# Second-layer attention and routing of a two-layer kernel: reordered last step, passes moved between engines, one-number routing lists

### What is the reference?

```python
# layer 0, experts: each of 8 experts takes its top 513 tokens of each batch
gate_vals, sel_idx = jax.lax.top_k(scores_t, capacity)
x = x + gb * scatter_add(gated)
# layer 1, attention: causal, linear (no softmax), q/k/v each a two-layer gelu MLP
scores = jnp.einsum('bid,bjd->bij', q, k) / scale * tril
out = layernorm(scores @ v) * ln_w + ln_b
x = x + ga * out
# layer 1, experts: each token goes to the one expert of its largest score
feats = layernorm(x) * (1 + cb) + sb
expert = jnp.argmax(feats @ centroids.T, axis=1)
alpha = sigmoid(jnp.sum(feats * centroids[expert], axis=-1))
y = feats + relu((layernorm(feats) * gamma + beta) @ W1.T + b1) @ W2.T + b2   # of that expert
x = x + gb * (alpha * y + (1 - alpha) * feats)
```

### Which lines change?

- The second layer's small weights are loaded once the first layer's last weights are split. The first tiles of X are read back without waiting for the last run (it holds tokens of the second batch alone), and their statistics are taken before the last block's output.
- The bias add of the attention's norm and the two passes that add the features move from GpSimd to VectorE. The modulation of the turned X and the bias of q move from VectorE to ScalarE.
- In step 7 the attention goes ahead of the features of group 6, whose parts are put between its tiles.
- Choosing each token's expert is done by step, for four tiles. The tanh for alpha goes into an added column of the feature rows, is gathered with them, and the gates are made block by block.
- The routing lists hold one fp16 number for each slot and batch, in place of six bf16 numbers for each slot; the product with the one-hot matrix is on VectorE instead of GpSimd, and the counts use bf16 matmuls.

```diff
...
-        feat_dram = nc.dram_tensor("feat_dram", [B * N, C], f32).ap()
+        feat_dram = nc.dram_tensor("feat_dram", [B * N, C + 1], f32).ap()
...
-        slot_gate1 = sb("slot_gate1", [P, B, NB1])
+        batch_half = sb("batch_half", [P, B, NB1])
+        gate_now = sb("gate_now", [P, OB, B])
...
+        RUNS = JB * E
+        assert (JB - 1) * RN >= CAP
...
-            sp.wait_ge(f_made, NB0 * E)
+            sp.wait_ge(w_lo_made, 4 * E)
...
-            for u in range(2):
-                sp.wait_ge(scattered[u], 16 * JB * E * JB // 2)
             for n, (g0, g1) in enumerate(PARTS):
+                if n == 0:
+                    sp.wait_ge(scattered[0], 16 * JB * RUNS // 2)
+                    sp.wait_ge(scattered[1], 16 * JB * (RUNS // 2 - 1))
+                if g0 == GB:
+                    sp.wait_ge(scattered[1], 16 * JB * RUNS // 2)
                 sp.dma_start(X[:, g0 * GT:g1 * GT], acc_v[:, g0 * GT:g1 * GT]).then_inc(x_back[n], 16)
+            sp.wait_ge(f_made, NB0 * E)
...
-                sp.wait_ge(xn_made, GT * (norms(g)[2] + 1))
-                sp.dma_start(feat_v[:, bass.ds((g - 1) * GT, GT)], feat_n[:]).then_inc(feat_stored, 16)
                 sp.wait_ge(fg_step, 2 * g)
                 sp.dma_start(out_v[:, bass.ds((g - 1) * GT, GT)], X[:, bass.ds((g - 1) * GT, GT)]).then_inc(base_stored, 16)
+                sp.wait_ge(xn_made, GT * (norms(g)[2] + 1))
+                sp.wait_ge(tanh_made, g)
+                sp.dma_start(feat_v[:, bass.ds((g - 1) * GT, GT)], feat_n[:]).then_inc(feat_stored, 16)
...
+                    if blk == E * NB0 - 1:
+                        reciprocal_root(pool, NL0 + 1)
...
-            def add_ln_bias(g, n, b):
-
-                pool.wait_ge(xn_made, GT * (n + 1))
-                nc.gpsimd.tensor_tensor(x_of(g), x_of(g), all_tiles(l1_row(b, 1)), ALU.add).then_inc(lnb_added, 1)
...
-                    h = g - 1
-                    pool.wait_ge(xn_made, GT * (n_x + 1))
-                    nc.gpsimd.tensor_tensor(feat_gb[:], feat[:], all_tiles(l1_row(h // GB, 4)), ALU.mult).then_inc(fg_step, 1)
-                    pool.wait_ge(fg_step, 2 * h + 1)
-                    reciprocal_root(pool, n_f + 1)
-                    nc.gpsimd.tensor_tensor(x_of(h), x_of(h), feat_gb[:], ALU.add).then_inc(fg_step, 1)
...
-            with pool.Fori(0, T // CT // 2) as i:
-                for u in range(2):
-                    c = 2 * i + u
-                    pool.wait_ge(block_hot, c + 1)
-                    pool.wait_ge(pack_ready, c + 1)
-                    nc.gpsimd.tensor_tensor(hot_pay1[:, u], hot_block[:, u].rearrange("p t (h o) -> p t h o", o=1).to_broadcast([P, CT, NB1, NP1]),
-                                            pay1[:, bass.ds(c * CT, CT)].rearrange("p t (o n) -> p t o n", o=1).to_broadcast([P, CT, NB1, NP1]),
-                                            ALU.mult).then_inc(pay_hot, 1)
...
+                    act.wait_ge(q2_ready, K * g + m + 1)
+                    nc.scalar.activation(aqT[:, s, m], bank[m][:], ACT.Identity, bias=a_bias[:, 3, m:m + 1], scale=Q_SCALE).then_inc(q2_made, 1)
...
+            def modulate_x(g, b):
+                for k in range(K):
+                    act.wait_ge(aT_ready, K * g + k + 1)
+                    nc.scalar.activation(aT[:, k], bank[k][:], ACT.Identity, scale=mod_col[:, 1, 1, k, bass.ds(b, 1)],
+                                         bias=mod_col[:, 1, 0, k, bass.ds(b, 1)]).then_inc(aT_made, 1)
...
+                if norms(g)[1] is not None:
+                    modulate_x(g + 2, (g + 2) // GB)
+                if not (isinstance(g, int) and g == 0):
+                    act.wait_ge(s_step, 5 * (g - 1) + 1)
+                    if not (isinstance(g, int) and g == 1):
+                        act.wait_ge(feat_stored, 16 * (g - 1))
+                    nc.scalar.activation(feat_n[:, :, C], best[:], ACT.Tanh, scale=0.5).then_inc(tanh_made, 1)
...
+                            if last and n_last(s, j):
+                                next_layer_rows()
+                                dve.wait_ge(x_back[0], 16)
+                                ln_stats(tiles_of(0), NL0)
...
+            def add_ln_bias(g):
+
+                nc.vector.tensor_tensor(x_of(g), x_of(g), all_tiles(g, 1), ALU.add).then_inc(lnb_added, 1)
...
+                alone = isinstance(g, int) and g == G - 1
+
+                def features():
                     sb_row = l1_row(h // GB, 3).rearrange("p b c -> p (b c)")
                     scaled_norm(tiles_of(h), feat_tiles, h // GB, 2, [sb_row] * GT, feat_tiles, n_x, 2 * g - 1, (fg_step, 2 * h))
-                if ahead:
-                    q_done(g + 1, 1 - u)
+
+                def add_features():
+                    nc.vector.tensor_tensor(feat_gb[:], feat[:], all_tiles(h, 4), ALU.mult).then_inc(fg_step, 1)
+                    dve.wait_ge(fg_step, 2 * h + 1)
+                    nc.vector.tensor_tensor(x_of(h), x_of(h), feat_gb[:], ALU.add).then_inc(fg_step, 1)
+
+                def feat_done():
+                    ln_apply(feat_tiles, [feat_n[:, j, 0:C] for j in range(GT)], n_f, before=(feat_stored, 16 * h))
+
+                if n_x is not None and not alone:
+                    ln_stats(tiles_of(h), n_x)
+                    features()
...
                     if isinstance(g, int) and g < 2:
                         dve.wait_ge(x_back[2 + g], 16)
-                    layer_norm(tiles_of(g + 2), xa_tiles, n_next)
+                    ln_stats(tiles_of(g + 2), n_next)
+                if n_x is not None and not alone:
+                    add_features()
                 if ahead:
                     v_done(g + 1, 1 - u)
-                if n_x is not None:
-                    layer_norm(feat_tiles, [feat_n[:, j] for j in range(GT)], n_f, before=(feat_stored, 16 * h))
+                if n_next is not None:
+                    ln_apply(tiles_of(g + 2), xa_tiles, n_next, before=(aT_ready, K * (g + 2)))
+                    add_ln_bias(g + 2)
+                if n_x is not None and not alone:
+                    ln_stats(feat_tiles, n_f)
...
+                        nc.vector.tensor_reduce(best[:], logit_h, AX.X, ALU.max).then_inc(s_step, 1)
+                        dve.wait_ge(s_step, 5 * h + 1)
+                        nc.vector.tensor_tensor(tie[:], logit_h, best[:].rearrange("p (t o) -> p t o", o=1).to_broadcast([P, GT, E]), ALU.is_equal).then_inc(s_step, 1)
+
+                        dve.wait_ge(s_step, 5 * h + 2)
+                        nc.vector.tensor_tensor(tie[:], tie[:], weight_e[:].rearrange("p (o e) -> p o e", o=1).to_broadcast([P, GT, E]), ALU.mult).then_inc(s_step, 1)
+                        dve.wait_ge(s_step, 5 * h + 3)
+                        nc.vector.tensor_reduce(top_rank[:], tie[:], AX.X, ALU.max).then_inc(s_step, 1)
+                        dve.wait_ge(s_step, 5 * h + 4)
+                        nc.vector.tensor_tensor(hot[:, bass.ds(h * GT, GT)], tie[:], top_rank[:].rearrange("p (t o) -> p t o", o=1).to_broadcast([P, GT, E]),
+                                                ALU.is_equal).then_inc(s_step, 1)
...
-                    if j == 0:
+                    if j == 0 and not alone:
                         logits_done()
                     dve.wait_ge(kvs_ready, GT * g + j + 1)
                     dve.wait_ge(state_made, 5 * g + 1 + j)
                     nc.vector.tensor_tensor(state[:, (j + 1) % 2], bank[5][:].rearrange("p (k c) -> p k c", k=K), state[:, j % 2], ALU.add).then_inc(state_made, 1)
-                    if j == 1 and n_next is not None:
-                        modulate_x(g + 2, (g + 2) // GB)
+                    if alone:
+                        if j == 0:
+                            ln_stats(tiles_of(h), n_x)
+                        elif j == 1:
+                            features()
+                        elif j == 2:
+                            ln_stats(feat_tiles, n_f)
+                        else:
+                            feat_done()
+                            add_features()
+                    elif j == 0 and n_x is not None:
+                        feat_done()
...
+                if alone:
+                    logits_done()
...
+            dve.wait_ge(s_step, HOTS + 1)
+            dve.wait_ge(feat_stored, 16 * G)
...
-                    for hot_of, iota, n, of, done in ((hot_block, iota_block, NB1, block_of, block_hot), (hot_row, iota_row, P, row_of, row_hot)):
-                        nc.vector.tensor_tensor(hot_of[:, u], iota[:].rearrange("p (o h) -> p o h", o=1).to_broadcast([P, CT, n]),
-                                                of[:, bass.ds(c * CT, CT)].rearrange("p (t o) -> p t o", o=1).to_broadcast([P, CT, n]),
-                                                ALU.is_equal).then_inc(done, 1)
...
+            def over_tiles(hot_of, iota, n, of, c):
+                return nc.vector.tensor_tensor(hot_of[:, c % 2], iota[:].rearrange("p (o h) -> p o h", o=1).to_broadcast([P, CT, n]),
```

(184 more changed lines are left out.)

208 lines of the change are left out of this document (60 added, 148 removed).

### Where does the old version spend its time?

How to read it: one execution, slowest core, us unless ns; L and a number is a source line. 1 busy time by engine, 2 the same in 40 slices (tenths; PEclk the granted TensorE clock), 3 DMA queues, 4 the chain that set the end, 5 groups by cost and what they waited for, 6 DMA issues and landing times.

```text
span 1566.7 us, 23487 instructions
## 1 busy us (share of the span) xinstructions
PE 1324.6 (85%) x7698; PEld 1102.3 (70%) x7699; DVE 930.3 (59%) x2447; ACT 523.1 (33%) x1015; POOL 514.1 (33%) x370
## 2 busy tenths in 40 slices
PE   8988898524399999999994998888896269999997
PEld 4566457314399999999994465665565269999996
DVE  3476557789766665766664177767766833333332
ACT  2322232110055546546541211111110045555553
POOL 1001000106755555655542022222222433333332
PEclk9998899665589999999997998999997579999998
DMA  6003001400034424443326400000000431212220
GB/s 225 1 1 108 1 0 50 140 0 0 15 95 98 94 42 99 93 96 68 72 28 182 206 0 27 28 27 27 27 28 27 187 107 32 38 30 35 38 31 11
DMA packets 81084, 94.55 MB, mean 60 GB/s; under 512 B 24608, under 2 KB 72240, under 8 KB 78720
## 3 DMA queue, kind: packets, MB, share of 16 engines
q1 hardware_dynamic: 43584, 67.49, 12.3%
q0 software_dynamic: 37440, 26.30, 10.5%
HBM read 64.22 MB, written 30.29 MB: 60 GB/s over the span
## 4 chain that ended last, share of the span: by engine, by line
PE 54%; issue 29%; DVE 10%; POOL 4%; DMA 1%; DVEq 0%; SPq 0%; POOLq 0%; ACT 0%
PE bank L1631 12%; PE bank L1804 9%; PE bank L1646 9%; PE bank L1827 9%; PE bank L1651 4%; PE bank L1680 3%; DVE hot_lo L1091 2%; DVE count_out L1008 1%; PE bank L1759 1%; POOL rstd L467 1%; PE bank L1763 1%; PE bank L1613 1%; PE bank L1684 1%; DVE stat L854 1%; PE bank L1689 1%
## 5 line engine op out<-in xcount | busy, mean ns | idle before, releaser
L467 POOL TENSOR_TENSOR rstd<-var_eps,half 128x4 f32<-128x4 f32 x48 | 52.2, 1087 | 546.9 <-DVE var_eps L865 546.9
L544 POOL DMA_INDIRECT acc_dram<-y_out,slot_tok x72 | 146.6, 2036 | 74.2 <-DVE y_out L1173 54.2
L729 ACT ACTIVATE hid_hi<-bank,b_now 128x342 fp32r<-128x342 f32 x192 | 105.3, 548 | 182.2 <-PE bank L1631 182.2
L1154 DVE TENSOR_TENSOR hid_lo<-hid,hid_hi 128x342 fp32r<-128x342 f32 x192 | 98.1, 516 | 84.9 <-ACT hid L733 83.9
L1804 PE MATMUL bank<-oT,w_now 128*128 128x128 f32 x1248 | 147.8, 277 | 0.0
L1804 PEld LDWEIGHTS bank<-oT,w_now 128*128 128x128 f32 x1248 | 144.7, 194 | 0.1
L1646 PE MATMUL bank<-w_hi,hid_hi 128*114 128x256 f32 x576 | 141.0, 284 | 0.0
L1827 PE MATMUL bank<-e_w,o_midT 128*128 x624 | 141.0, 379 | 0.0
L1646 PE MATMUL bank<-w_lo,hid_hi 128*114 128x256 f32 x576 | 139.3, 280 | 0.0
L1631 PE MATMUL bank<-pT_hi,w_hi 128*128 128x342 f32 x384 | 125.7, 327 | 2.9 <-DVE pT_lo L1126 2.9
L788 ACT ACTIVATE o_midT<-bank,o_b 128x128 f32<-128x128 f32 x312 | 85.2, 383 | 128.5 <-DVE o_b L1393 123.3
(11 more groups left out here) (305 smaller groups left out, 2682.1 us busy)
## 6 DMA issues: line engine op xcount, KB each, us to landing
w_raw<-L_ffn_w_in SPq DMA_DIRECT2D x16, 1024.0 KB, 7.4
e_w<-ew_in SPq DMA_DIRECT2D x16, 1024.0 KB, 15.0
norm_dram<-xn SPq DMA_DIRECT2D x8, 512.0 KB, 3.0
acc_dram<-X SPq DMA_DIRECT2D x8, 512.0 KB, 3.8
feat_dram<-feat_n SPq DMA_DIRECT2D x8, 512.0 KB, 3.0
y_dram<-X SPq DMA_DIRECT2D x8, 512.0 KB, 3.9
X<-L_attn_x_in SPq DMA_DIRECT2D x1, 2048.0 KB, 17.0
X<-acc_dram SPq DMA_DIRECT2D x1, 2048.0 KB, 14.0
```

The lines of the kernel that those rows point to most:

```text
L544: nc.gpsimd.indirect_dma_start(out=acc_dram, out_offset=bass.IndirectOffsetOnAxis(ap=slot_tok[0:RB, blk // NB0, blk % NB0:blk % NB0 + 1], ...
L729: nc.scalar.activation(hid_hi[:, m], bank[2 + m % 4][:, 0:RN], ACT.Gelu, bias=b1_now[:, v, m:m + 1]).then_inc(hid_hi_made, 1)
L1154: nc.vector.tensor_tensor(hid_lo[:, m], hid[:, m % 4], hid_hi[:, m].bitcast(f32), ALU.subtract).then_inc(hid_lo_made, 1)
```

### How long did it take before?

| what | value |
|---|---|
| median of 3 runs | 1568.12 us (1566.1 to 1568.88) |
| the profiled execution's own time | 1568.5 us |
| its span | 1566.7 us |
| granted TensorE clock, mean | 0.899 |
| busy: TensorE (PE) | 1324.6 us, 85% |
| busy: VectorE (DVE) | 930.3 us, 59% |
| busy: ScalarE (ACT) | 523.1 us, 33% |
| busy: GpSimd (POOL) | 514.1 us, 33% |

### Faster or slower?

Change in run time: -4.5%.

The changed kernel takes 1496.17 us (median; 1492.02 to 1496.59), against 1567.11 us for the kernel before in the same comparison: a ratio of 0.9546, 95% interval 0.9518 to 0.9573, 71 us less. The profiled execution took 1492.02 us; its span is 1490.3 us, its mean granted clock 0.918. Busy: TensorE 1296.5 us, VectorE 901.3, ScalarE 544.6, GpSimd 447.9.

A forecast was written before the change was run, and what follows sets the result against it. The prediction took waits on handovers (turn, attention steps, routing) as the bound where the change acts, TensorE running almost without gaps elsewhere. Its terms, 17 + 26 + 11 + 7 = 61 us, lead from 1568 to 1507 us, between 1490 and 1532.

The forecast's parts named there:

- The attention steps: Second layer's attention: TensorE's waits for the keep-product, 19.8 us in five steps, and smaller ones mostly vanish; 26 us less.
- the two pairs of passes that leave VectorE: Attention steps: two pairs of passes go from VectorE to ScalarE; counted within the 26 us, without a separate size.
- The turn: From last expert matmuls to first projection, 22.5 us: early loads and first statistics leave about 5 us; 17 us less.
- The last step: Step 7, whose attention starts 20.9 us after step 6's ends: attention first overlaps the features but is slowed; 11 us less.
- The routing: Before the last expert blocks: GpSimd's 4.15 us product leaves a ring of four rounds for a small VectorE one; 7 us less.
- The feared wait of the scan for the last feature store: Routing: the scan now waits for that store, behind a tanh; counted within the 7 us less, without its own size.
- The expert blocks: Last expert blocks: they gain a small gate operation off the path; 0 us change.
- The way to a slower time: About 1580 us if passes take 2.35 us on VectorE, pacing eight attention steps, and the turn gains nothing; slower 0.04.

### Why was the prediction right in its time, and where its steps missed?

The kernel fell from 1567 to 1496 us where 1507 was forecast, within the range of 1490 to 1532; the forecast sum of 61 us less stands against 71.8 in the profiles. Four of its five terms missed in size, and not all one way: two were too large by 6.4 us together, two too small by 16.3. That the total came so near is in part luck.

**The main cause** is that VectorE's normalisations no longer run beside GpSimd's large passes in the attention steps. Before, four instructions that normalise the features took 5.35 us, from 1035.75 us in one step, while two passes ran on GpSimd:

```profile
...
1035.61 2.35 POOL L595 TENSOR_TENSOR X<-X,a_out 128x1024 f32 x1
...
1037.93 2.39 POOL L576 TENSOR_TENSOR X<-X,l_row 128x1024 f32 x1
...
```

TensorE waited for the product behind them, 3.4 to 4.1 us in each of five steps. With the three passes moved to VectorE and nothing else changed, the same four took 1.38 us, the attention stage (from the first projection to the last state product of step 6) fell from 319.8 to 293.8 us, and the kernel from 1565.4 to 1539.8 us. The prediction named this step and was right in it. It took the move itself to be what counts, and there it was too narrow: with the passes put back on GpSimd in the changed kernel, the stage took the same 282.2 us as with all of the change, since there they meet no normalisation. In that stage either remedy is enough. On the mechanism the Trainium skill says, in "Trainium Architecture — The Big Picture", section "What this means for kernel authors", that VectorE and GpSimd contend for one shared pair of ports in SBUF, and that it is an exclusive lock and not a division of bandwidth. The trace agrees: one normalising instruction takes 0.40 us by the median, and up to 2.43 us beside a pass of 2.35 to 2.39.

**The attention steps** were to give 26 us, worked out from TensorE's waits, once the passes are on VectorE and two pairs of small ones on ScalarE. They gave 37.6, and the waits as such were well sized: TensorE's idle time in the stage fell by 24.5 us. (That the three passes alone gave 26.0 us is chance: 17.2 of them are waits, 8.8 faster matmuls.) The missing term is the granted clock. The same 1099 matmuls were busy for 288.5 us before and 275.4 after, at a granted clock of 0.93 and 0.98 (full speed, 2.4 GHz, is 1; the lower level is half of it). Behind such a wait the next three groups of matmuls took 2.08, 1.91 and 1.06 us instead of 1.03, 1.03 and 0.59; these three and a later one, in TensorE's timeline of the kernel before:

```profile
...
1041.79 2.08 PE L1759 MATMUL bank<-av_tok,ak_tok 128*128 128x256 f32 x4 [4.12 <-DVE state L1269]
1043.65 1.91 PE L1763 MATMUL bank<-state,aqT 128*128 128x256 f32 x4
1045.36 1.06 PE L1765 MATMUL bank<-av_tok,score 128*128 128x256 f32 x2
...
1046.81 1.03 PE L1759 MATMUL bank<-av_tok,ak_tok 128*128 128x256 f32 x4
...
```

With 16 idle products in each wait these groups ran at full speed, and the kernel before became 4.7 us faster though it did more work; the whole 13.1 us did not come back that way, as in half of the steps the idle products were slow themselves. Nor is the long wait alone to blame. In the kernel before the groups at this place were slow in all six steps, in five of them behind the wait. With the passes alone moved no wait over 0.5 us was left at this place, and they were still slow in four steps of six. In the changed kernel they were slow in two. With the features put first again in its last step, which leaves this stage as it is, they were slow in four, and the stage took 3.4 us longer. So some 3 of the 13.1 us can come and go without any change to the stage.

**ScalarE's share** of those 37.6 us is some 7 to 12. The prediction named the two pairs of passes that leave VectorE and gave them no price of their own. With the passes on VectorE, 11.6 us is the difference between two kernels that have the same places of its normalisations and value bias: 293.8 us of the stage with the query bias and the modulation on VectorE, 282.2 with them on ScalarE. Of these 7.3 us are idle time of TensorE and 4.3 its clock (busy for 279.7 us against 275.4). With the query bias VectorE waits for TensorE's queries in the middle of its chain and hands over the values' bias late: TensorE waits 8.8 us for it in six steps, up to 1.7 in one. These two kernels differ in the turn and the routing too, which lie outside the stage, and in choosing the experts by step, which adds work to VectorE in the faster one; ScalarE's move was not tried by itself. A further theory, that the new places of the value bias and of the features' normalisation pay, fell: at their old places the changed kernel took 1495.9 us.

**The turn** was to give 17 us, by an estimate of 5 us for what remains. It gave 14.9, as 7.6 remain. The term that missed is the statistics, which were to be done by the last matmul's end: VectorE makes the next layer's rows and then the statistics from 830.4 to 834.6 us, 2.2 us past the end of the matmuls at 832.4, and the normalisation waits for them. What follows took 5.4 us (834.6 to 840.0), near the estimate. The last block's output stands behind the statistics too, but the chain of waits does not pass through it. No run changed the turn alone; it is read from the trace, here from lines of the changed kernel's timelines (TensorE, then VectorE):

```profile
...
831.27 1.11 PE L1697 MATMUL bank<-w_hi,hid_lo 128*114 128x256 f32 x8
...
```

```profile
...
834.43 0.16 DVE L874 SCALAR_TENSOR_TENSOR var_eps<-spread,mean_dif 128x4 f32<-128x4 f32 x1
834.51 0.42 DVE L1194 TENSOR_TENSOR y_b<-bank,b_row 114x256 f32<-114x256 f32 x1
...
835.87 1.75 DVE L883 TENSOR_SCALAR xa<-X,mean,rstd 128x256 f32<-128x256 f32 x4 [0.42 <-POOL rstd L492]
...
```

**The last step** was to give 11 us by overlap, and gave 6.7; with the features ahead of the attention again the stretch took 42.9 us, 5.7 more. The prediction read the room from TensorE's gap of 20.9 us. VectorE, the busiest engine of this stretch, works for 33 us of it with either order, and only its idle time could go: 11.0 us of 43.9 before, of which 4.3 are left.

**The routing** was to give 7 us, and gave 11.7. The ring of four rounds, from the first one-hot matrix to the copy of the packed lists, fell from 20.8 to 9.6 us. GpSimd's product left it, and the small comparison that ran beside that product on VectorE shrank too. These are three of the four in the kernel before, with GpSimd's product beside them, and all four in the kernel after (line, operation, shapes, count; busy us, mean ns):

```profile
L1365 DVE TENSOR_TENSOR hot_block<-iota_block,block_of 128x312 bf16<-128x312 f32 x3 | 9.6, 3211 | 1.1 <-PE bank L1781 1.1
```

```profile
L1393 DVE TENSOR_TENSOR hot_block<-iota_block,block_of 128x312 f16<-128x312 f32 x4 | 1.9, 476 | 0.0
```

The first one of the kernel before ran ahead of GpSimd's products and took 0.48 us. So a VectorE instruction is slow beside a GpSimd pass here too, at 3.2 us against 0.48, and the prediction had not seen it here. The feared wait of the scan for the last feature store is there and takes 1.6 us. It is part of the 3.0 us saved ahead of the ring. Behind the ring 2.5 us were given back, with the gather. No run took these parts of the routing apart; they are read from the two traces.

**The expert blocks** were to stay as they are, and did: 294.8 us against 295.7. The way to a slower time did not come about: VectorE's passes of 1024 columns took 1.23 us and not GpSimd's 2.35, VectorE paces no attention step, and the turn gained.

### What carries over to other kernels?

Where an engine's instruction is far longer in one place than in another with the same shape, look at what GpSimd does at that moment, before blaming the order of work. Moving the pass to VectorE or moving it in time are then two remedies for one cause, and only one has to be paid for. When pricing a wait of TensorE, look also at how long the matmuls behind it take against the same ones elsewhere, and price an overlap by the idle time of the engine that carries the work, not by the gap of the one that waits.

### What did the runs show of the hardware that was not expected?

Behind a wait of 4.1 us three groups of matmuls took 2.4 us more than the same groups elsewhere. The granted clock also falls with no such wait: in two of six steps of the changed kernel; in one of them, behind 16 products of 8 columns and with no wait over 0.4 us, a group that takes 1.03 us elsewhere took 1.92 (TensorE's timeline):

```profile
...
1034.81 1.95 PE L1782 MATMUL bank<-cent,aT 128*128 128x8 f32 x16 [0.34 <-ACT aT L771]
1036.62 1.38 PE L1712 MATMUL bank<-ident,xa 128*128 128x128 f32 x8
1037.79 1.92 PE L1815 MATMUL bank<-av_tok,ak_tok 128*128 128x256 f32 x4
...
```

Why this step and not the next is open: with the same code in this stage, a second kernel showed it in four steps of six. And the first gathers landed 5.8 us after their issue instead of 2.8, where the routing had become short enough for them to fall into the load of the second layer's expert weights, which moves over 400 GB/s at that time; that this load is the reason was not tried.
